# Four matmuls on constants per image in the attention of a fused vision-text kernel

## What was changed

A constant tile of ones is filled at the start. `keep_busy` multiplies 128 x 128 of it with 128 x 256 of it into a PSUM bank; the result is not read, and the next group of matmuls in that bank overwrites it. It is called four times per image: once ahead of the transposed scores, twice ahead of the queries and keys (there the two waits change places, so that the bank is free), and once behind the transposes of the row maxima.

```diff
-CONSTS = 6
+CONSTS = 7
...
+        dense = sb("dense", [128, 128 + 256], F16)
...
+            nc.gpsimd.memset(dense[:, :], 1.0).then_inc(consts, 1)
...
-            pe.wait_ge(consts, 5)
+            pe.wait_ge(consts, 6)
...
+            def keep_busy(bank):
+                pe.matmul(bank[:, 0:256], dense[:, 0:128], dense[:, 128:384], start=True, stop=True)
...
                 if runs(known, 1):
+                    keep_busy(ps_s[:, 0])
                     pe.wait_ge(qm_ready, n + base)
...
                 if runs(known, 0):
-                    pe.wait_ge(aT_ready, n + base + 1)
                     if known is None or known + base >= 2:
                         pe.wait_ge(o_ready, n + base - 1)
+                    keep_busy(ps_q)
+                    keep_busy(ps_q)
+                    pe.wait_ge(aT_ready, n + base + 1)
...
                         last.then_inc(mT_ps, 1)
+                        keep_busy(ps_s[:, 0])
```

## The program it belongs to

```python
def _L0_attn_ref(x, w_qkv, w_proj, b_proj):
    qkv = jnp.einsum('bnc,dc->bnd', x, w_qkv)
    qkv = qkv.reshape(B, N, 3, H, Dh).transpose(2, 0, 3, 1, 4)
    q, k, v = (qkv[0], qkv[1], qkv[2])
    attn = jnp.einsum('bhnd,bhmd->bhnm', q, k) * scale
    attn = jax.nn.softmax(attn, axis=-1)
    out = jnp.einsum('bhnm,bhmd->bhnd', attn, v)
    out = out.transpose(0, 2, 1, 3).reshape(B, N, C)
    return jnp.einsum('bnc,dc->bnd', out, w_proj) + b_proj
...
h = _L0_tok_ref(x, L0_tok_gamma, L0_tok_beta, L0_tok_W, L0_tok_b)
h = jnp.concatenate([h, txt], axis=1)
h = h + _L0_attn_ref(_layernorm(h, axis=-1), L0_attn_w_qkv, L0_attn_w_proj, L0_attn_b_proj)
h = h + _L0_ffn_ref(_layernorm(h, axis=-1), ...)   # a second attention, then the experts
```

## Baseline

| | |
|---|---|
| median of three runs | 1153.44 us (1153.13 to 1155.74) |
| the profiled execution's own time | 1155.36 us |
| its span in the profile | 1153.5 us |
| TensorE matmuls busy | 914.3 us (79%) |
| VectorE busy | 726.1 us (63%) |
| GpSimd busy | 490.0 us (42%) |
| ScalarE busy | 471.1 us (41%) |
| mean granted clock of TensorE | 0.674 |

### Profiler output for the unedited kernel

How to read it: one execution, slowest core, us unless ns; L and a number is a source line. 1 busy time by engine, 2 the same in 40 slices (tenths; PEclk the granted TensorE clock), 3 DMA queues, 4 the chain that set the end, 5 groups by cost and what they waited for, 6 DMA issues and landing times.

```text
span 1153.5 us, 31509 instructions
## 1 busy us (share of the span) xinstructions
PE 914.3 (79%) x10696; PEld 790.4 (69%) x10697; DVE 726.1 (63%) x2400; ACT 471.1 (41%) x932; POOL 490.0 (42%) x832
## 2 busy tenths in 40 slices
PE   0688497877889985788898888898629998899985
PEld 0687386766778884677787777787527776777764
DVE  5457566676676674577877888787744444444442
ACT  0113243443443332455555545555414444344442
POOL 4933334334334436335565646565622333322322
PEclk9888555555555565565555565555558999899998
DMA  8645202112100000000000000010032222222221
GB/s 193 164 132 144 73 2 78 46 41 82 45 0 0 0 1 1 2 2 12 28 13 9 30 9 13 9 30 10 24 97 30 30 36 34 34 31 34 34 34 22
DMA packets 30955, 46.41 MB, mean 40 GB/s; under 512 B 5688, under 2 KB 24027, under 8 KB 30883
## 3 DMA queue, kind: packets, MB, share of 16 engines
q1 hardware_dynamic: 19096, 33.16, 10.4%
q0 software_dynamic: 9984, 8.76, 5.2%
q10 hardware_dynamic: 1834, 3.95, 1.3%
HBM read 32.92 MB, written 11.72 MB: 39 GB/s over the span
## 4 chain that ended last, share of the span: by engine, by line
PE 35%; issue 24%; POOL 18%; DVE 13%; DMA 6%; ACT 2%; SPq 1%; POOLq 1%; DVEq 0%; ACTq 0%
PE ps_s L1398 13%; POOL p_lo L582 9%; PE ps_q L1283 6%; PE ps_q L1212 4%; DMA pixT<-in_pixT 3%; POOL routed L641 2%; DVE mpad L1051 2%; PE ps_o L1291 2%; PE ps_q L1411 2%; PE ps_v L1298 2%; DVE x L1161 2%; DVE xs L1170 1%; POOL rstd_s L616 1%; PE ps_a L1327 1%; POOL stream L625 1%
## 5 line engine op out<-in xcount | busy, mean ns | idle before, releaser
L582 POOL TENSOR_TENSOR p_lo<-probs,p_hi 81x243 f16<-81x243 f32 x256 | 164.7, 674 | 184.6 <-ACT probs L741 183.5
L1283 PE MATMUL ps_q<-aT,w_qk 96*128 96x81 f16 x2304 | 169.4, 271 | 41.1 <-DVE aT L994 26.4
L1283 PEld LDWEIGHTS ps_q<-aT,w_qk 96*128 96x128 f16 x2304 | 158.2, 145 | 53.8 <-DVE aT L994 30.3
L1398 PE MATMUL ps_s<-xs,w 97*128 97x128 f16 (+1 forms) x1728 | 160.2, 237 | 28.8 <-issue 17.9
L1398 PEld LDWEIGHTS ps_s<-xs,w 97*128 (+1 forms) x1728 | 127.9, 103 | 62.6 <-issue 39.1
L1174 DVE TENSOR_TENSOR hs<-h,hs 128x384 f16<-128x384 f32 x96 | 53.0, 553 | 126.6 <-ACT hs L802 126.6
L1342 PE MATMUL ps_q<-values,p_hi 81*81 81x33 f16 x768 | 106.8, 220 | 9.4 <-DVE k_low L1037 5.2
L1342 PEld LDWEIGHTS ps_q<-values,p_hi 81*81 81x81 f16 x768 | 101.9, 168 | 14.2 <-issue 6.9
L1344 PE MATMUL ps_q<-values,p_lo 81*81 81x17 f16 x768 | 104.8, 209 | 0.0
L1344 PEld LDWEIGHTS ps_q<-values,p_lo 81*81 81x81 f16 x768 | 99.5, 170 | 0.0
L654 POOL TENSOR_TENSOR tick<-minus_one,eps 1x1 f32<-1x1 f32 x48 | 8.6, 180 | 203.2 <-ACT ys L810 174.9
(11 more groups left out here) (223 smaller groups left out, 2016.6 us busy)
## 6 DMA issues: line engine op xcount, KB each, us to landing
w_whole<-in_e SPq DMA_DIRECT2D x16, 576.0 KB
pix<-in_pix SPq DMA_DIRECT2D x16, 367.5 KB
pixT<-in_pixT SPq DMA_DIRECT2D x16, 367.5 KB, 4.7
picked<-routed SPq DMA_DIRECT2D x48, 97.0 KB, 1.9
w_center<-in_w_center SPq DMA_DIRECT2D x5, 576.0 KB, 11.5
out<-stream SPq DMA_DIRECT2D x4, 486.0 KB
w_qk<-in_qk ACTq DMA_DIRECT2D x2, 576.0 KB
routed<-rows,slot POOLq DMA_INDIRECT x64, 2.6
```

What stands on the lines that cost most here:

```text
L582: last = tt(p_lo[:, p, r], probs[:, r], p_hi[:, p, r], ALU.subtract)
L1283: last = pe.matmul(ps_q[:, (a * GROUPS + g) * SEQ:(a * GROUPS + g + 1) * SEQ], w_qk16[:, block, w, c, a, g, :], aT[:, p, x, c, :], start=( ...
L1398: last = pe.matmul(ps_s[:, 2 * p + half, m * TILE:(m + 1) * TILE], w1[0:k, bass.ds(first + at, 128)], xs[0:k, p, x, c, :], start=(i == 0), ...
```

## A guess before measuring

TensorE at the lower clock was taken to bound the attention; savings of 21, 5 and 2 us made about 28 off 1153.4, giving 1126 us (1075 to 1175). The 32 us price, if the clock stays, is not in that sum.

## Timing with the edit

Run time went up by 0.98%.

| | before | after |
|---|---|---|
| median, same chip | 1153.85 us (1153.13 to 1155.74, 4 runs) | 1165.84 us (1163.09 to 1166.99, 4 runs) |
| span of the profiled execution | 1153.5 us | 1164.1 us |
| TensorE matmuls busy | 914.3 us | 953.1 us |
| mean granted clock | 0.674 | 0.675 |

The ratio is 1.0098, 95% interval [1.0076, 1.0119]: 12 us slower. TensorE is busy 38.8 us longer, and the mean clock is the one of before.

A forecast was written before the change was run, and what follows sets the result against it.

The forecast's parts named there:

- The step that failed: Attention blocks: four added matmuls per image lengthen TensorE's unbroken work and fill gaps, bringing more rises and mean clock about 0.75.
- 21, 5 and 2 us: Savings forecast from the faster clock: first-block images without the weight split, first-block images with it, and the second block.
- The gain per image: First block, where TensorE is the limit: 14 images without weight split shorter by 1.5 us, 18 with it by 0.3 us.
- The price if the clock stays: Four added matmuls take 1.0 us per image, partly in idle time; 0.5 us on the path, 32 us over 64 images.
- Little to gain in the second block: Second block: at the fast clock TensorE only waits longer for VectorE; gain 0 to 0.1 us per image, 2 us.
- The way to the other side: Clock falls back, constants paid at 1.2 GHz in a full engine: 0.35 us per image, near 1175 us; slower 0.36.

## Review

### Why the prediction was wrong

It forecast 1126 us and faster; measured were 1165.84 us and 1.0% slower, inside the wide stated range but on the other side of the time before.

- **The main cause.** The constants cost their own time at 1.2 GHz in the first attention block, where TensorE has little idle time, and the clock gives nothing back. With them in the first block alone the kernel took 1165.65 us, the whole loss; with all four left out and the rest of the change kept it took 1154.47 us, no loss. From the first image's values to the last's, the first block grew from 305.7 to 318.0 us. Four constants take 0.86 us per image; 23 of the 31 distances between images grew by 0.52 us each, 12.0 us together.
- **The step that failed: "the added work lengthens the unbroken stretch and fills gaps, so I expect more rises, and a mean clock of about 0.75".** There were 21 rises in place of 20, 71.6 us at the full clock in place of 68.3, and the mean clock was 0.55 in both blocks (0.675 over the whole execution, 0.674 before). Everything that was to save time (21, 5 and 2 us) hung on it. That one rise followed an unbroken stretch was shown; that any longer unbroken stretch brings one was not, and the same trace spoke against it: from 350 to 410 us TensorE was busy 57.20 of 60 us and the clock stayed at 0.50 all along.
- **More clock did not pay for it either.** With 512 columns in each constant the clock did go to 0.66 and 0.67 (0.746 over the whole execution), and the kernel took 1170.61 us, 1.6% more than before. TensorE was busy 13.0 us less in the first block than with 256 columns, but its waits for VectorE's row maxima grew from 8.2 to 17.9 us, and the block was no shorter (320.6 against 318.0 us). The Trainium skill ("TensorE: Matmul & The Clock Gate", section "What's actually happening") states that the slow clock is the default and that activity releases it. The run with 512 columns agrees in direction; the 57.20 busy us of 60 at 0.50 show that a busy row in the profile does not by itself mean the faster clock.
- **The gain per image was over-sized for a mean clock.** It was put at 1.5 us in 14 images of the first block and 0.3 us in 18 with the weight split. The split is in eight images, not eighteen. About 1.5 us is what the one image gained that lay wholly at the full clock, in the run with 512 columns (7.63 us against 9.08 or 9.16). In the kernel before, a first-block image with one rise in it was 0.3 to 0.6 us shorter than the like ones without, 0.04 us where VectorE splits weights (12.32 against 12.36), and in the second block hardly at all (11.29 us with one and 11.28 without, side by side).
- **The price if the clock stays was over-sized.** It was put at 0.5 us per image over 64 images, 32 us. One constant costs 0.215 us from start to start, not the estimated 0.25. Of the 0.86 us per image, the first block pays 0.40 on average (12.3 us over the 31 distances): 0.52 in an image that TensorE limits and nothing where VectorE splits expert weights, since there TensorE waits over 2 us anyway. The second block pays nothing on balance (346.2 us from its first image to its last, 347.0 before).
- **Little to gain in the second block: right, and it holds for the cost as well.** The images there are mostly 11.2 to 11.5 us apart, with a rise in them or without, so TensorE's speed does not set the distance; of its 49.7 us of waits there before the change, all but 2.0 us were for VectorE. It got 20.9 us more work in the same 353 us, and its waits for the low parts of the normalised rows and for `qm` (the queries with the row maxima put in) shrank by 17.5 us.
- **The way to the other side** was the right mechanism: the clock falls back as before and the constants are paid at 1.2 GHz. It was priced at 0.35 us per image over all 64; it is about that over half of them.

What stays open: four matmuls of 8 columns at the same places still cost 0.32% [0.18, 0.46]. The first block had as much time at the full clock with them as before (27.3 us) and late images without a rise were 0.12 us longer, so it is their presence; whether it is the weight load or the break in the order was not separated. Nor was it shown why 512 columns lifted the clock and 256 did not, or what the whole attention would take at the full clock; the one image of 7.63 us is all that the runs show of that.

### What to carry to other kernels

In this kernel filler work for the clock's sake was paid at the lower clock in the images that TensorE limits, and the rises it was to bring did not come: before adding it, look in the trace for stretches with as much work at the full clock, and for busy stretches at the lower one, not only for one rise that followed busy time. Look also at which steps have idle time to give: here the same four matmuls were free in one block and cost 4% of the other (12.3 of 305.7 us). And read the granted clock of the changed kernel first; where it didn't move, what is left is the price. Where it did move, look for the engine that is waited for next: here it was VectorE.

### What the runs showed of the hardware

- Before the change the clock stayed at 0.50 for 60 us with TensorE busy 57.20 us of it. Its mean in the two attention blocks was 0.54 and 0.56 before, 0.55 in both with four constants of 256 columns per image, and 0.66 and 0.67 with four of 512.
- With over three times as much time at the full clock (232.1 against 71.6 us) the kernel was not faster: the first block took 320.6 us from its first image to its last against 318.0, with 17.9 us of waits for VectorE's row maxima against 8.2.
- Two matmuls of 256 columns (128 x 128 weights, float16) in a row at the lower clock took 0.43 us from the first start to the next group's, 0.215 us each, while each is listed with 0.42 us.
